# A fused attention and four-direction state-space block on one core: small matmuls padded to 128x128, the residual put in its bank first, table loads written out, the steps of an image in a new order, and a new first image

**Profile.** How to read it: one execution, slowest core, us unless ns; L and a number is a source line. 1 busy time by engine, 2 the same in 40 slices (tenths; PEclk the granted TensorE clock), 3 DMA queues, 4 the chain that set the end, 5 groups by cost and what they waited for, 6 DMA issues and landing times.

```text
span 950.5 us, 8874 instructions
## 1 busy us (share of the span) xinstructions
PE 846.2 (89%) x2178; PEld 362.0 (38%) x2178; DVE 834.1 (88%) x632; ACT 586.4 (62%) x798; POOL 819.5 (86%) x374
## 2 busy tenths in 40 slices
PE   5679989898998989899898998989899898989876
PEld 2234434343443434344343443434344343433322
DVE  2489999899998999989899899989999899989992
ACT  3575666658566584856758476665856657585341
POOL 0499999988989889898998999898898988989990
PEclk9799999899998999989998999989999899999997
DMA  1588888787777978779697888978878897887860
GB/s 47 193 325 282 311 264 332 257 309 272 273 296 252 336 261 305 277 254 333 240 328 252 294 284 270 331 251 312 271 284 288 257 334 263 305 274 275 324 251 3
DMA packets 78051, 258.35 MB, mean 272 GB/s; under 512 B 13104, under 2 KB 15408, under 8 KB 78000
## 3 DMA queue, kind: packets, MB, share of 16 engines
q1 hardware_dynamic: 78000, 257.79, 78.2%
HBM read 254.60 MB, written 3.15 MB: 271 GB/s over the span
## 4 chain that ended last, share of the span: by engine, by line
PE 47%; ACT 18%; issue 13%; DVE 11%; POOL 5%; DMA 4%; DVEq 0%; SPq 0%; POOLq 0%; ACTq 0%
PE ps_y L546 31%; ACT ps_x L730 5%; ACT L730 4%; DVE state L1027 3%; POOL inp L879 3%; PE ps_y L537 3%; PE ps_x L531 3%; DVE state L1041 2%; DMA c_all<-bc_dram 2%; DVE yg L1049 2%; DMA b_all<-bc_dram 2%; DVE ps_x L1017 2%; ACT L712 2%; POOL state L885 2%; PE ps_w L411 2%
## 5 line engine op out<-in xcount | busy, mean ns | idle before, releaser
L879 POOL TENSOR_TENSOR inp<-du,b_all 128x1024 f32<-128x1024 f32 x224 | 521.7, 2353 | 36.9 <-DVE ps_x L1034 25.8
L546 PE MATMUL ps_y<-state,packed 128*128 128x512 f32 x1024 | 496.1, 627 | 8.7 <-POOL state L885 7.2
L1034 DVE TENSOR_TENSOR_SCAN ps_x<-ps_x,inp 128x1024 f32<-128x1024 f32 x144 | 327.1, 2282 | 34.7 <-ACT ps_x L730 34.7
L730 ACT ACTIVATE ps_x<-step,a_neg 128x1024 f32<-128x1024 f32 x224 | 248.3, 1113 | 143.6 <-DVE state L1041 71.5
L546 PEld LDWEIGHTS ps_y<-state,packed 128*128 128x128 f32 x1024 | 202.6, 202 | 253.3 <-issue 234.6
L885 POOL TENSOR_TENSOR state<-state,c_all 128x1024 f32<-128x1024 f32 x112 | 261.9, 2351 | 42.9 <-DVE state L1027 42.9
L1034 DVE TENSOR_TENSOR_SCAN state<-ps_x,inp 128x1024 f32<-128x1024 f32 x80 | 180.5, 2273 | 2.5 <-ACT ps_x L730 1.5
L1041 DVE TENSOR_TENSOR state<-ps_x,c_all 128x1024 f32<-128x1024 f32 x144 | 172.0, 1213 | 1.2
L1027 DVE TENSOR_TENSOR_SCAN state<-decay,ps_x 128x1024 f32<-128x1024 f32 x32 | 72.8, 2276 | 2.8 <-ACT decay L737 2.7
L531 PE MATMUL ps_x<-u,w_b_wide 128*128 128x512 f32 x128 | 62.8, 614 | 4.5 <-DVE state L1041 4.5
L459 PE MATMUL ps_w<-xpad,w_conv 128*128 128x512 f32 x128 | 62.4, 611 | 3.3 <-ACT xpad L692 3.3
(11 more groups left out here) (116 smaller groups left out, 635.7 us busy)
## 6 DMA issues: line engine op xcount, KB each, us to landing
c_all<-bc_dram SPq DMA_DIRECT2D x256, 512.0 KB, 5.6
b_all<-bc_dram SPq DMA_DIRECT2D x224, 512.0 KB, 6.3
xt<-in_x_t SPq DMA_DIRECT2D x32, 64.0 KB, 4.9
bc_dram<-bc_rows SPq DMA_DIRECT2D x32, 64.0 KB, 1.7
out<-ofin SPq DMA_DIRECT2D x16, 64.0 KB, 6.3
packed<-in_packed SPq DMA_DIRECT2D x1, 635.0 KB, 4.1
packed<-in_packed SPq DMA_DIRECT2D x1, 129.0 KB, 2.4
w_qkv<-in_w_qkv SPq DMA_DIRECT2D x1, 64.0 KB, 2.0
```

Source lines behind the costliest of these rows:

```text
L546: last = mm(ps_y[:, HALF * half:HALF * (half + 1)], ident, state[n % H_RING][:, HALF * half:HALF * (half + 1)], start=(n == 0), stop=(n == ...
L730: f(ps_x[n % 2][:, :], step[b.buf][:, :], ACT.Exp, scale=a_neg[:, n:n + 1]).then_inc(ps_decay_done, 1)
L879: tt(inp[i % IN_RING][:, :], du[b.buf][:, :], b_all[i % B_RING][:, :], ALU.mult).then_inc(pool_inputs, 1)
L1034: v.tensor_tensor_scan(held if KIND[n] == "P" else x, x, inp[i % IN_RING][:, :], 0.0, ALU.mult, ALU.add).then_inc(scans, 1)
```

**Old kernel.**

- median of 3 runs: 952.5 us (952.26 to 953.2)
- the profiled execution: 952.36 us, span 950.5 us
- mean granted clock of TensorE: 0.947
- busy: PE / DVE / POOL / ACT: 846.2 / 834.1 / 819.5 / 586.4 us
- PEld busy: 362.0 us
- DMA: 258.35 MB, 78.2% of 16 engines' span
- share of the chain that ended last: PE 47%, ACT 18%, issue 13%, DVE 11%, POOL 5%, DMA 4%

**Computes.**

```python
# 1: attention over 256 pixels against 64 pooled ones
theta = x @ w_theta; phi = maxpool2x2(x @ w_phi); g = maxpool2x2(x @ w_g)
attn = softmax(theta @ phi.T)
x = x + sigma * ((attn @ g) @ w_o + b_o)
# 2: four directions (as is, flipped in w, in h, in both), each a sequence of 256
xn = rmsnorm(x, rms_w1)
hs, gate = split(xn @ W_in.T, 2)
u = silu(causal_conv4(hs) + conv_b)
dt_r, B, C = split(u @ W_x.T, [16, 32])
dt = softplus(dt_r @ W_dt.T + b_dt)
state = exp(dt * A) * state + dt * B * u      # scan over the sequence, 16 states n
y = sum_n(state_n * C_n) + u * D
h = rmsnorm(x + (y * silu(gate)) @ W_out.T, rms_wf)
# 3: mean of the four directions, flipped back, then layernorm over the 64 channels
```

**Change tried.**

- **Padding.** `theta`, `pooled`, `gw`, `attn`, `attn_t`, `w_mean` and the squares get 128 partitions or columns, zeroed once at the start by GpSimd where nothing else writes, and the matmuls of `scores`, `attn_turn`, `mean_square`, `out_mean` and `out_square` use all 128 rows and columns. The moving columns of each stay as they are.
- **Residual first.** `hid_proj` added the residual x2 by an identity matmul behind each pair of products. Now `hid_residual` puts it into `w1` with `start=True` before the gated values are there, and `hid_proj` adds to it.
- **Table loads.** `silu_table` and `exp_table` are steps of their own; every change of set is written out.
- **Order.** The calls in `steps` of all five engines move, and product 15 goes to the end of its own image's step. The pieces below show two engines.
- **First image.** Matmuls on zeros (`warm`) go into the waits of TensorE's prologue, the second image's attention is interleaved with the first image's projections, and `bc_proj` comes before `step_proj`.

The diff, cut (`prologue` is that of TensorE, the two `steps` are the beginning of that of GpSimd and the two ends of that of VectorE):

```diff
             def scores(j):
...
-                       pooled[PHI:PHI + KEY, :], start=True, stop=True)
-                mm(attn_bank(j)[0:POOLED, 2 * C:4 * C], pooled[G:G + VAL, :],
-                   packed[G:G + VAL, START["w_o"]:START["w_o"] + 2 * C], start=True, stop=True
+                       pooled[:, 0:POOLED], start=True, stop=True)
+                mm(attn_bank(j)[:, 2 * C:4 * C], pooled[:, :], w("w_o"), start=True, stop=True
                    ).then_inc(scores_done, 1)
...
-                mm(w0[:, 0:L], mean_sq[:, :], x2sq[:, :], start=True, stop=True).then_inc(ms_done, 1)
+                mm(w0[:, 0:L], mean_w[:, :], x2sq[:, :], start=True, stop=True).then_inc(ms_done, 1)
...
-            def hid_proj(j):
-                pe.wait_ge(yg_done, DIRS * (j.num + 1))
+            def hid_residual(j):
                 if j.num < IMAGES - 1:
                     pe.wait_ge(bc_rows_done, j.num + 2)
                 at_least(pe, ofin_done, j.num)
-                for e in range(2):
-                    to = w1[:, L * e:L * (e + 1)]
-                    for rows in range(2):
-                        mm(to[C * rows:C * (rows + 1), :], w("w_out"), yg[:, 2 * e + rows, :], start=True, stop=False)
-                    last = mm(to, ident, x2[j.num % X2_RING][:, :], start=False, stop=True)
+                for rows in range(2):
+                    mm(w1[C * rows:C * (rows + 1), :], ident[:, C * rows:C * (rows + 1)],
+                       x2[j.num % X2_RING][:, :].unsqueeze(1).broadcast_to([128, 2, L]), start=True, stop=False)
+
+            def hid_proj(j):
+                pe.wait_ge(yg_done, DIRS * (j.num + 1))
+                for d in range(DIRS):
+                    rows, e = d % 2, d // 2
+                    last = mm(w1[C * rows:C * (rows + 1), L * e:L * (e + 1)], w("w_out"), yg[:, d, :],
+                              start=False, stop=(e == 1))
                 last.then_inc(hid_mm, 1)
...
-                    last = mm(w1[0:C, 0:L], w_mean[:, :], hnorm[:, e, :], start=(e == 0), stop=(e == 1))
+                    last = mm(w1[:, 0:L], w_mean[:, :], hnorm[:, e, :], start=(e == 0), stop=(e == 1))
...
+            def silu_table(j):
+                act.preload_act_table_set(SILU)
+
+            def exp_table(j):
+                act.preload_act_table_set(EXP_LN)
...
             def prologue():
                 second = first + 1
+                pe.wait_ge(warm_zeroed, 1)
+                warm(6)
...
                 mean_square(first)
+                qkv(second)
+                warm(2)
+                scores(second)
+                warm(2)
                 pe.wait_ge(conv_weights_ready, 1)
                 conv(first, 0)
                 conv(first, 1)
+                attn_turn(second)
                 pe.wait_ge(weights_ready, 1)
                 gate_proj(first)
+                bc_proj(first)
                 step_proj(first, 1)
                 step_proj(first, 0)
-                bc_proj(first)
                 spread_b(first, 0)
-                qkv(second)
-                scores(second)
-                attn_turn(second)
                 attn_out(second)
...
             def steps(b, done, coming, later):
-                product(b, 4)
                 scan_input(b, 8)
                 scan_input(b, 9)
+                product(b, 4)
                 scan_input(b, 10)
                 scan_input(b, 11)
+                scan_input(b, 12)
                 if coming:
                     scan_weight(coming)
...
             def steps(b, done, coming, later):
-                if done:
-                    product(done, 15)
                 scan(b, 0)
...
                 if coming:
                     scan_input(coming, 0)
+                product(b, 15)
```

More of the change, by code:

```diff
@@ L404, in step_weights, with warm @@
                 mm(ps_y[:, 0:I], w("w_x_dt", R), w("w_dt", R), start=True, stop=True).then_inc(step_w_done, 1)
+            def warm(count):
+                for _ in range(count):
+                    mm(ps_x[0][:, 0:128], warm_zero[:, :], warm_zero[:, :], start=True, stop=True)
             def qkv(j):
@@ L593, in steps @@
                 if done:
+                    hid_residual(done)
                     hid_proj(done)
@@ L614, in steps @@
                     bc_proj(coming)
+                sum_state(b, 5)
+                sum_state(b, 6)
+                if done:
+                    out_square(done)
+                skip(b, 0)
                 if later:
                     qkv(later)
-                sum_state(b, 5)
-                sum_state(b, 6)
-                if later:
-                    scores(later)
-                skip(b, 0)
-                if done:
-                    out_square(done)
                 sum_state(b, 7)
@@ L626, in steps @@
                 sum_state(b, 9)
+                if done:
+                    out_final(done)
                 skip(b, 1)
@@ L629, in steps @@
                 if later:
+                    scores(later)
+                sum_state(b, 11)
+                sum_state(b, 12)
+                if later:
                     attn_turn(later)
-                if done:
-                    out_final(done)
-                sum_state(b, 11)
+                if coming:
+                    spread_b(coming, 0)
                 if later:
                     attn_out(later)
-                if coming:
-                    spread_b(coming, 0)
-                sum_state(b, 12)
             program(pe, prologue, steps, finish)
@@ L851, in steps @@
                 ps_decay(b, 15)
+                if later:
+                    softmax_exp(later)
+                    attn_copy(later)
             program(act, prologue, steps, finish)
@@ L967, in setup @@
                 dve.wait_ge(wf4_done, 1)
[L968 removed]
+                for cols in range(2):
+                    v.tensor_scalar(w_mean[:, C * cols:C * (cols + 1)], w("ident2"), -1.0 / C, wf4[:, :], ALU.add, ALU.mult)
                 for k, n in enumerate(BY_DVE_IN):
@@ L1078, in prologue @@
                 attn_norm(second)
+                first_bc(first)
+                scan_input(first, 0)
             def finish(j):
-                product(j, 15)
                 gated(j)
@@ L1110, in steps @@
                 product(b, 8)
-                if later:
-                    pooling(later)
                 scan(b, 9)
@@ L1117, in steps @@
                     out_norm(done)
+                product(b, 11)
+                if later:
+                    pooling(later)
+                scan(b, 12)
+                scan(b, 13)
                 if later:
                     row_max(later)
-                product(b, 11)
-                scan(b, 12)
+                scan(b, 14)
                 if later:
                     attn_norm(later)
-                scan(b, 13)
-                scan(b, 14)
                 product(b, 14)
```

133 lines of the change are left out of this document (71 added, 62 removed).

**Outcome.** The edit saved 6.9% of the run time.

The changed kernel takes 887.38 us (886.07 to 888.34, 4 runs) against 952.46 (4 runs): a ratio of 0.9314, 95% interval 0.9298 to 0.9331. The forecast was 893 with a range of 883 to 913. The profiled execution has a span of 885.1 us against 950.5, 65.4 less; the mean granted clock went from 0.947 to 0.983.

| stretch | before | after | forecast | measured |
|---|---|---|---|---|
| to the first scan of image 14 | 825.59 | 763.49 | -54.1 | -62.1 |
| image 14 | 53.49 | 51.83 | -1.6 | -1.7 |
| image 15, first scan to gate | 54.74 | 53.72 | -2.3 | -1.0 |
| gate to end | 16.68 | 16.06 | -1.2 | -0.6 |

A forecast was written before the change was run, and what follows sets the result against it. VectorE, busy 52.03 us an image, was taken as the bound. From 952.4: 49.1 for 14 images, 1.6 for image 14, 5.0 for the start, 2.3 and 1.2 at the end come off, giving 893; range 883 to 913.

The forecast's parts named there:

- An image takes 52.7: Steady image: VectorE's 52.03 plus waits left of 0.17, 0.30 and 0.17, against 56.2 before; 14 images give 49.1.
- an image cannot take less than 52.03 us: VectorE's busy time in one image, taken as the floor unless VectorE's own work falls.
- seven brackets: VectorE's idle time in image 7 before the change, listed as waits of 3.73 us in all.
- The local term: Decay 7 on ScalarE starts 1.26 earlier; VectorE's wait before scan 7 falls from 1.46 to 0.30.
- The drain of about 1.38 a switch: ScalarE's table loads: a rule the prediction set aside; by it the time would be 39 us above forecast.
- the wait is gone: VectorE's wait at the output normalisation, mean 1.65, goes because TensorE's square mean comes earlier, with 2.1 to spare.
- Padding alone brings nothing: TensorE's clock: if it follows how busy the engine was, the shorter gap brings the gain, not the padding.
- the thin one: Load of c 8: issued at 23.9, needed at 29.9, fits barely and only at the median load of 5.6.
- The other loads have over 6 us: Loads other than c 8 have more than 6 us before they are needed.
- signs of being wrong: The forecast is wrong if the image period exceeds 53.7 or a DMA is named ahead of a VectorE instruction.
- A: Rival: TensorE's clock still drops or c 8 lands late; row maximum or product 8 waits 1.0 an image; 908; chance 0.24.
- D: Rival: attention output 5.5 late on TensorE stops VectorE at scan 1; an image takes 57.2; 956; chance 0.05.

The follow-up runs named there:

- a_oldtables: The changed kernel with the three inserted table loads of the kernel before, all else as changed: 913.24 us, ratio 0.9602.
- b_order: The kernel before with only the changed kernel's order of steps; matmuls, table loads, residual and first image as before: 928.11 us, ratio 0.9745.

**Why the prediction held, and where it did not.**

The time was within the range, 5.6 under the forecast. Part of that is luck: the steady images and the start gave 8.0 more than forecast and the end 1.9 less. The sum also counted waits on VectorE, whichever edit removes them, so it could come out right with a wrong account of which part pays. By its steps:

- **"An image takes 52.7".** Measured 52.19, image 7 even 51.83. The step that failed is "an image cannot take less than 52.03 us": that number held small idle times that the timeline does not put in brackets. (The "seven brackets" of image 7 are six, with the sum of 3.73 that stands there; and the 52.03 of rows 1 are of 56.00 us, not of 55.76, so that the two values agree is in part chance.) Before, product 2 starts 2.32 after scan 2, whose result it reads (439.23 to 441.55); in the new order the next image's input normalisation stands between them, and each starts where the one ahead leaves off (405.74, 407.94, 408.26), so 0.12 is gone. The gate started 2.41 after scan 1 and now starts 2.18 after it, since its sums are there in time; and behind scan 14 stands a small step of the attention that starts 2.19 after it, where product 14 started 2.31 after it. These are 0.47 of the 0.56 by which image 7 without its two waits (51.47) is below 52.03; the rest is small change that was not followed. The waits left were sized about right (0.19 and 0.17 against 0.30 and 0.17), and the third, at scan 6, is gone.
- **The table loads.** The local term was right: decay 7 starts at the end of its load, scan 7 waits 0.19. The account was wrong. I gave the loads 1.16 + 0.23 an image and the order of TensorE the 1.65 at the output normalisation. The loads alone give 3.6 an image (56.2 to 52.65), because the softplus behind decay 8 comes 1.4 earlier and closes the gap. The order alone leaves a gap of 2.24 and gives 24 us. Had I followed the gained 1.26 to the next thing in ScalarE's queue and from there to TensorE, which waits for the softplus by 2.14, the coupling was to be read from rows 5 and 7.
- **The drain of about 1.38 a switch**, which the Trainium skill, page "ScalarE: Activation LUTs", section "What ACT_TABLE_LOAD costs", adds to each load, is not in this case. Behind 89 of the 93 loads of the changed kernel the next activation starts within 0.04, and ahead of them ScalarE stands still for 0.02.
- **TensorE's order.** Gap forecast 0.7, measured 0.46; the clock stays up; square mean at 31.9 after the first scan of the image (430.79 - 398.92) against 32.1. The walk was right to a few tenths. The time behind the gate was 1.02 (404.75 to 405.77) against 1.2. But "the wait is gone" was no gain by itself: with the square mean moved alone, 949.24, the wait goes to scan 15.
- **"Padding alone brings nothing"** is wrong for the kernel before (931.15), right for the changed one (887.97). The step that failed is reading "the gap lowers the clock" as "only the gap does". The sentence of the Trainium skill, page "TensorE: Matmul & The Clock Gate", section "What's actually happening", says only that the gate follows how busy the engine was; that padding alone then brings nothing was my inference. Here padding changed what followed a gap of the same length, by 21 us.
- **The loads.** c 8 was named as the thin one; product 8 does wait, by 0.20 to 1.04 in four images, but mostly c 11 was late (0.24 to 1.14 in five), which the walk passed over. "The other loads have over 6 us" holds, since c 11 is issued 30.5 after the first scan and needed 37.6 after it; that 6 us are enough was the error. In image 8 the load took 8.3, and rows 10 have 8.6 as the longest. One of the prediction's signs of being wrong came true: the chain names a DMA ahead of a product of VectorE, though the period is below 53.7.
- **GpSimd** waits 1.00 before input 9 and 0.18 before input 11; forecast 1.3 before input 9.
- **Start and end.** Forecast 5.0 for the start; the old one costs 5.3, and in the traces image 1 starts 8.8 earlier than before. The end gave 1.6 instead of 3.5: product 8 and scan 15 of the last image wait 1.04 and 0.36, and TensorE waits for GpSimd's products in images 14 and 15 (up to 2.92).

The rivals: A (clock falls, cover tears) is what a_oldtables and b_order do, at 913 and 928; its 1.0 an image is 0.35 to 1.15 there, in most of the images where the clock falls, and scan 7 waits its 1.46 besides, which A did not have. D, the attention chain late at the image boundary, did not come; scan 1 waits in no image but the first (0.48).

The parts do not add up. Against the kernel before, the loads alone save 50, padding 21, filling the gap 32, the order 24, and the whole change 65. All four act on the same stretch: the loads and the filling close the gap, padding keeps the clock up behind it in every second image, and the order leaves the gap and moves what VectorE waited for. No run parts the last of these from the rarer falls that come with it.

**What to carry to other kernels.**

When an instruction comes earlier, follow the gain down its own queue and into the queue that waits for it; the first wait it removes may be the smallest part. Look for places where TensorE waits for 2 us in the midst of a full queue: work without a wait of its own, moved there, was worth 32 us here, without a single instruction more. And test parts singly before crediting them, since here four different edits saved 21 to 50 us on the stretch behind one gap.

**What the runs showed of the hardware.**

- A gap of 2.1 to 2.4 us in TensorE's queue was followed by a stretch at 1.2 GHz in each of the 15 images that project B and C ahead, before the change. Behind gaps of 2.1 to 3.0 it was 8 of 15 with the padding alone, 8 of 15 with the old table loads in the changed kernel (padded), 9 of 15 with the gap made again and 12 of 15 with the order alone (both with small matmuls). So neither the length of the gap nor the padding decides it alone.
- Gaps of 0.40 to 0.90 at that place were followed by none, in eight kernels. Gaps of 1.69 to 1.79 ahead of the gated values were followed by one in 4 of 14 images, with the late residual.
- One such fall cost 1.65 us of an image of 55.18 in the kernel with the gap made again, and 1.8 (55.53 against 53.76) with the padding alone.
- A load of 512 KB that was issued behind a store and another load took 8.3 us from issue to use; the move of one load ahead of that store took all waits away at the product that needs c 11 in the profiled execution.
- A product that reads the scan just before it on VectorE starts 2.32 after the scan's start (439.23 to 441.55, before), and an instruction that does not read it 2.20 after (405.74 to 407.94, changed).
